# Layer-norm statistics of the fronts issued earlier, and the last cross attention begun beside the last attention half, its exponentials per head on ScalarE

### What does this kernel compute?

```python
x = x + L0_attn(layernorm(x))      # 16 heads of 16, ALiBi, causal softmax, output projection
x = x + L0_xattn(layernorm(x))     # 16 heads of 64, context of 77 rows
x = x + L0_ffn(layernorm(x))       # ternary weights, 8 bit activations, inner 1024
x = x + L1_attn(layernorm(x))      # gated attention of power 2, causal, 16 heads
x = x + L1_xattn(layernorm(x))     # 8 heads of 64, softmax over 77 context rows
x = x + L1_ffn(layernorm(x))       # blockwise FP4 rounding, inner 704

def xattn(x, context):
    scores = einsum('bhid,bhjd->bhij', heads(x @ Wq), heads(context @ Wk)) * D ** -0.5
    attn = softmax(scores, axis=-1)
    out = einsum('bhij,bhjd->bhid', attn, heads(context @ Wv))
    return merge(out) @ Wo + bo
```

### Which lines change?

The statistics of a front (`stats_a`) are a step of their own, put one head group ahead of the front, and a pause of the same modelled cost stands in their old place. For the last batch's second cross attention, `x_stats` computes the statistics by halves of four tiles, each right after the last group's attention half; its weights are loaded ahead of the last group, into the operand buffers that this group doesn't use and `xnT`; and its steps begin in the list at 0.98 of the last attention stream, which ends the preceding batch's dense steps at 1.05. There VectorE takes the row maxima and their negatives, and ScalarE takes each head's exponential straight from the bank, with the negated maximum as bias and the row sum as a second output. Some modelled costs change (`normalise`, `b_up`, `f_hscale`, the end of the output projection), and with them the order of the steps.

```diff
 def front_steps(l, b):
-    yield ("stats_a", l, b), LN_COST
+    yield ("pause",), LN_COST
...
-        yield ("normalise", n, half), 300
+        yield ("normalise", n, half), 345
...
         yield ("far", n, half), 600
+        if n == 2 * BATCH * NG - 1:
+            yield ("x_stats", 1, n // NG % BATCH, half * TPB, (half + 1) * TPB), 0
...
     if b + 1 < BATCH:
+        yield ("stats_a", *((0, b + 2) if b + 2 < BATCH else (1, 0))), 0
         yield from values_steps(0, b + 1)
...
-                          (out_projection_steps(b), OUT, 0.10, 0.80))
+                          (out_projection_steps(b), OUT, 0.10, 0.60))
...
     yield from merged((maxima_steps(0), MAXIMA, 0.40, 0.75), (values_steps(0, 0), VALUES, 0.0, 1.0))
+    yield ("stats_a", 0, 1), 0
...
+        if (b, g) == (BATCH - 1, NG - 1):
+            yield ("x_load", 1, b), 0
+            yield ("x_begin", 1, b), 0
         beside = [(powers_steps(n + g), POWERS, 0.0, 1.0)]
+        if g == 0 and b < BATCH - 1:
+            yield ("stats_a", 1, b + 1), 0
...
-            yield ("x_exp", l, b, t), 0
+            if is_last(l, b):
+                yield ("x_exps", l, b, t, 0), 0
+            else:
+                yield ("x_exp", l, b, t), 0
         elif stage == 4:
+            if is_last(l, b):
+                yield ("x_exps", l, b, t, 1), 0
             yield ("x_scale", l, b, t), 0
...
-            yield ("b_up", b, t, stage - 2), 560
+            yield ("b_up", b, t, stage - 2), 487
...
-                yield ("f_hscale", b, t), 348
+                yield ("f_hscale", b, t), 261
...
-    yield ("x_begin", l, b), START_COST
+    if not last:
+        yield ("x_begin", l, b), START_COST
...
-                                         (dense_steps(1, BATCH - 2), cross1 + ffn1, 0.0, 1.0))]
-    order += [step for step, _ in dense_steps(1, BATCH - 1)]
+                                         (dense_steps(1, BATCH - 2), cross1 + ffn1, 0.0, 1.05),
+                                         (dense_steps(1, BATCH - 1), cross1 + ffn1, 0.98, 1.7))]
...
+            def x_stats(l, b, first, end):
+                if l == 0:
+                    go.wait_ge(*empty("proj", b, end - 2))
+                else:
+                    go.wait_ge(x_powered, 2 * (b + 1) * NG - (2 - end // TPB))
+                layer_norm_stats(b, "c", first, end)
...
+                if is_last(l, b):
+                    e.tensor_scalar(mx[:, h0:h0 + n], mx[:, h0:h0 + n], -1.0, None, ALU.mult).then_inc(x_limits_made, 1)
+                    return
...
-                go.wait_ge(probs_x_expd, number + 1)
-                note(e.tensor_reduce(rs, pv_, op=ALU.add, axis=AX.X))
-                after()
+                if is_last(l, b):
+                    for part in range(len(GROUPS[l])):
+                        go.wait_ge(*empty("x_score", l, b, t, part))
+                else:
+                    go.wait_ge(probs_x_expd, number + 1)
+                    note(e.tensor_reduce(rs, pv_, op=ALU.add, axis=AX.X))
+                    after()
                 e.reciprocal(rs, rs).then_inc(sums_x_made, 1)
...
+            def x_exps(l, b, t, part):
+                bank = bank_of("x_score", l, b, t, part)
+                probs, limits, sums = (cross_mem[l, b][k][:, t % 2] for k in (4, 6, 7))
+                h0, n = GROUPS[l][part]
+                go.wait_ge(x_limits_made, len(GROUPS[l]) * t + part + 1)
+                if part == 0 and t >= 2:
+                    go.wait_ge(*full("x_pT", l, b, t - 2, (-(-XHEADS[l] * M // P) - 1) // TPB * TPB))
+                for h in range(h0, h0 + n):
+                    ex = e.activation(probs[:, h * M:(h + 1) * M], bank[:, (h - h0) * M:(h - h0 + 1) * M], ACT.Exp,
+                                      bias=limits[:, h:h + 1], accum_out=sums[:, h:h + 1])
+                ex.then_inc(scalar_emptied, 1)
```

More of the change, by code:

```diff
@@ L421, in pieces @@
             yield from ffn(t, stage - 11)
-    if (l, b) in ((0, 0), (0, 1), (0, 2), (1, BATCH - 1)):
+    if (l, b) in ((0, 0), (0, 1), (0, 2)):
         yield ("x_load", l, b), 0
-    yield ("x_begin", l, b), START_COST
+    if not last:
+        yield ("x_begin", l, b), START_COST
     if (l, b) == (1, 0):
@@ L427, in dense_steps @@
     if last:
-        yield from staged(NT, ((0, 0), (1, 1), (2, 2), (5, 3), (3, 2), (6, 3), (4, 2), (10, 3), (11, 5), (17, 9), (14, 7), (16, 8), (18, 9), (12, 5), (15, 7), (13, 6)), pieces)
+        yield from staged(NT, ((1, 1), (0, 0), (2, 2), (5, 3), (3, 2), (6, 3), (4, 2), (10, 3), (11, 5), (17, 9), (14, 7), (16, 8), (18, 9), (12, 5), (15, 7), (13, 6)), pieces)
     elif l:
@@ L444, in schedule @@
     opening = VALUES + EXPS + 2 * MAXIMA
-    cross0, cross1, weights0, weights1, weights_fp4, ffn0, ffn1 = 78000, 48000, 58000, 14962, 43800, 47000, 94000
+    cross0, cross1, weights0, weights1, weights_fp4, ffn0, ffn1 = 78000, 48000, 58000, 14969, 43800, 47000, 94000
     phases = [(chained(opening_steps(), first_layer_steps(0)), opening + round0,
@@ L456, in schedule @@
             phases.append((second_layer_steps(b), round1, dense_steps(1, b - 1), cross1 + ffn1))
-    order = [step for step, _ in merged((front_steps(0, 0), FRONT0, 0.0, 1.0), (fold_steps(0, 0, 3), 3 * FOLD, 0.0, 1.0))]
+    order = [("stats_a", 0, 0)] + [step for step, _ in merged((front_steps(0, 0), FRONT0, 0.0, 1.0), (fold_steps(0, 0, 3), 3 * FOLD, 0.0, 1.0))]
     order += [("load", 0), ("load", 1)] + [step for step, _ in fold_steps(0, 3, 3)]
@@ L461, in schedule @@
     order += [step for step, _ in merged((second_layer_steps(BATCH - 1), NG * POWERS, 0.0, 1.0),
-                                         (dense_steps(1, BATCH - 2), cross1 + ffn1, 0.0, 1.0))]
-    order += [step for step, _ in dense_steps(1, BATCH - 1)]
+                                         (dense_steps(1, BATCH - 2), cross1 + ffn1, 0.0, 1.05),
+                                         (dense_steps(1, BATCH - 1), cross1 + ffn1, 0.98, 1.7))]
+    for t in (0, TPB):
+        assert order.index(("x_stats", 1, BATCH - 1, t, t + TPB)) < order.index(("x_norm", 1, BATCH - 1, t))
     return [s for s in order if s[0] != "pause"]
@@ L486, in emptied_fill @@
         return (*step[:3], 0) if step[3] + 2 >= -(-FF1 // P) else None
+    if kind == "x_exps":
+        return ("x_score", *step[1:])
+    if kind == "x_score" and is_last(*step[1:3]):
+        return None
     return step if kind in FILLS_A_BANK and kind != "qk" else None
@@ L513, in emptied_by @@
         return "vector" if squared_by_vector(*step[2:]) else "scalar"
+    if step[0] == "x_score" and is_last(*step[1:3]):
+        return "scalar"
     return "scalar" if step[0] in EMPTIED_BY_ACT else "vector"
@@ L541, in __init__ @@
                 self.result[step] = results
-            elif kind == "qk" or done and kind != "cut":
+            elif kind in ("qk", "x_score") or done and kind not in ("cut", "x_exps"):
                 results += 1
-                self.result[done or step] = results
+                self.result[step if kind == "x_score" else done or step] = results
             if done:
@@ L598, in build @@
         mask_qk, mask_kq = sb("mask_qk", [P, HALF], BF16), sb("mask_kq", [P, TPB, P], BF16)
-        operands = sb("operands", [P, 4, HG * T], BF16)
-        SQ, SK = [[operands[:, 2 * k + i, :].rearrange("p (h t) -> p h t", h=HG) for i in range(2)] for k in range(2)]
+        SQ = [sb(f"SQ{i}", [P, HG, T], BF16) for i in range(2)]
+        SK = [sb(f"SK{i}", [P, HG, T], BF16) for i in range(2)]
         V_all = sb("V", [P, NT, H * VD + STRIP - VD])
@@ L622, in build @@
         tern_scale = sb("tern_scale", [P, 3])
-        stats_mem = {s: (sb(f"ln_stats_{s}", [P, NT, 6]), sb(f"ln_mv_{s}", [P, NT, 2]), sb(f"ln_y_{s}", [P, NT]),
-                         sb(f"ln_t_{s}", [P, NT]), sb(f"ln_v_{s}", [P, NT])) for s in "ab"}
+        ln_stats, ln_t, ln_v = sb("ln_stats", [P, NT, 6]), sb("ln_t", [P, NT]), sb("ln_v", [P, NT])
+        stats_mem = {s: (ln_stats, sb(f"ln_mv_{s}", [P, NT, 2]), sb(f"ln_y_{s}", [P, NT]), ln_t, ln_v) for s in "abc"}
         xn_a = [sb(f"xn_a{i}", [P, 2, C]) for i in range(2)]
@@ L648, in build, with cross_carved @@
             ([2, 2, P], F32), ([2, 2, P], F32), ([2, C], F32), ([2, C], F32), ([4, 4 * M], F32), ([4, 2, C], F32))
-        def cross_carved(l, arena):
+        def cross_carved(l, first, second, rest):
             rows = XHEADS[l] * M
[L651 to L657, removed]
+            shapes = ([([CC, rows], F32), ([2, CC, P], F32), ([C], F32)], [([-(-rows // P), C], F32)],
+                      [([2, rows], F32), ([-(-rows // P), P], F32), ([2, XHEADS[l]], F32), ([2, XHEADS[l]], F32)])
+            if first is rest:
+                A, xT, bias, VO, *others = carve(*shapes[0], *shapes[1], *shapes[2], arena=first)
+            else:
+                (A, xT, bias), (VO,), others = [carve(*s, arena=m) for s, m in zip(shapes, (first, second, rest))]
+            return A, VO, xT, bias, *others
```

(37 more changed lines are left out.)

### What did one profiled run look like?

One profiled execution on the slowest core, in us unless ns is written; L12 is line 12 of the kernel. 1 busy time (PEld: TensorE's weight loads), 2 busy tenths in 40 slices (PEclk: granted clock), 3 DMA queues, 4 the chain that ended last, 5 costly groups with the idle time before them and its releaser, 6 DMA issues. The chain is left out here.

```text
span 2806.2 us, 41837 instructions
## 1 busy us (share of the span) xinstructions
PE 2307.5 (82%) x15458; PEld 1361.7 (49%) x15518; DVE 1951.4 (70%) x4986; ACT 1392.2 (50%) x2697; POOL 671.7 (24%) x844
## 2 busy tenths in 40 slices
PE   7897789978899677788778877888988799889777
PEld 4443345535455333445345444554555455555455
DVE  2754676687577987677856678677766786677687
ACT  4355343435434433334555567645764566656421
POOL 0010012000021011220023322334533444445222
PEclk9798899979999987899899888998999999989999
DMA  6545221202412112312121121312121222110100
GB/s 181 119 108 130 49 70 39 51 23 66 125 29 57 33 32 56 97 25 47 25 63 31 41 47 34 80 34 49 32 53 30 50 53 51 31 35 9 28 1 15
DMA packets 102670, 149.62 MB, mean 53 GB/s; under 512 B 11962, under 2 KB 90146, under 8 KB 95842
## 3 DMA queue, kind: packets, MB, share of 16 engines
q1 hardware_dynamic: 102466, 146.94, 22.5%
HBM read 97.88 MB, written 49.02 MB: 52 GB/s over the span
## 5 line engine op out<-in xcount | busy, mean ns | idle before, releaser
L1876 ACT ACTIVATE prob<-bank 128x512 f32<-128x512 f32 x576 | 323.8, 601 | 346.1 <-PE bank L973 187.9
L1914 ACT ACTIVATE prob<-prob 128x512 f32<-128x512 f32 x576 | 342.5, 632 | 130.1 <-DVE prob L1476 129.2
L1422 DVE CUSTOM_DVE_ANT_0 bank<-bank,mask_qk 128x128 f32<-128x128 f32 (+3 forms) x512 | 244.3, 505 | 94.5 <-PE bank L956 93.8
L2132 POOL TENSOR_TENSOR prob<-prob,Y 128x256 f32<-128x256 f32 (+1 forms) x320 | 213.0, 676 | 304.9 <-ACT prob L1914 301.2
L956 PE MATMUL bank<-operands 102*128 102x512 bf16 (+3 forms) x768 | 218.0, 358 | 74.6 <-DVE row_max L1422 14.0
L973 PE MATMUL bank<-operands 105*128 105x512 bf16 (+3 forms) x768 | 227.6, 344 | 32.4 <-DVE row_max L1426 9.8
L1193 PE MATMUL bank<-arena 128*128 128x256 f32 (+2 forms) x880 | 241.0, 399 | 8.9 <-ACT arena L2004 8.6
L1164 PE MATMUL bank<-arena 128*128 128x385 f32 (+2 forms) x576 | 225.1, 516 | 6.6 <-ACT arena L1811 3.4
L1476 DVE TENSOR_SCALAR prob<-bank 128x512 int32<-128x512 int32 x288 | 192.5, 681 | 45.8 <-PE bank L1043 45.1
L1043 PE MATMUL bank<-operands 96*128 96x512 bf16 (+3 forms) x768 | 190.7, 339 | 28.9 <-DVE arena L1640 9.4
L1249 PE MATMUL bank<-arena 128*128 128x352 f32 x512 | 187.8, 498 | 15.7 <-ACT arena L1811 11.0
(11 more groups left out here) (218 smaller groups left out, 4480.7 us busy)
## 6 DMA issues: line engine op xcount, KB each, us to landing
qk_dram<-qk_parts SPq DMA_DIRECT2D x128, 192.0 KB, 2.8
operands<-qk_dram SPq DMA_DIRECT2D x64, 384.0 KB
operands<-qk_dram SPq DMA_DIRECT2D x64, 256.0 KB
operands<-qk_dram SPq DMA_DIRECT2D x64, 128.0 KB
A_dram<-arena SPq DMA_DIRECT2D x48, 154.0 KB
VO_dram<-arena SPq DMA_DIRECT2D x48, 154.0 KB
arena<-A_dram SPq DMA_DIRECT2D x4, 1232.0 KB, 12.5
arena<-VO_dram SPq DMA_DIRECT2D x4, 1152.0 KB
```

Of the source, the lines that this page charges most:

```text
L1422: masked = e.tensor_tensor_reduce(bank[:, 0:width], bank[:, 0:width], mask_qk[:, HALF - width:HALF], 1.0, NEG, ALU.add, ALU.max, to)
L1876: e.activation(prob[number % NPROB][:, :], bank[:, :], ACT.Exp).then_inc(scalar_emptied, 1)
L1914: e.activation(pr, pr, ACT.Square, bias=EPS_POW / 2, scale=0.5).then_inc(squared, 1)
L2132: e.tensor_tensor(mine, mine, factors, ALU.mult).then_inc(diag_decayed, 1)
```

### How fast was the old version?

| | before |
|---|---|
| median of three runs | 2806.18 us |
| profiled execution, its own time | 2807.52 us |
| its span | 2806.2 us |
| mean granted TensorE clock | 0.919 |
| TensorE matmul busy | 2307.5 us (82%) |
| VectorE busy | 1951.4 us (70%) |
| ScalarE busy | 1392.2 us (50%) |
| GpSimd busy | 671.7 us (24%) |

### What was expected?

It took TensorE (busy 82%) and VectorE (70%) to wait, where the change acts, for VectorE's long dependent chains. The sum was 2806 - 12 (fronts) - 15 (tail), costs at zero, = 2779 us, range 2763 to 2797.

### Did it help?

Change in run time: -0.43%.

The changed kernel took 2795.88 us in the median of five runs (2789.88 to 2796.62), the kernel before 2809.05 us beside it (five runs, 2805.13 to 2812.7): a ratio of 0.9957, 95% interval 0.9942 to 0.9973, so 8 to 16 us faster where 27 us were forecast.

What follows compares the result with a forecast made beforehand.

Steps and rivals of the forecast that it cites:

- The fronts' term: At seven fronts' first norms: 5.85 us blocks leave, 41 us of VectorE time done elsewhere; 12 us taken as gained.
- a quarter to a third of the 41 us: Share of the VectorE time moved from ahead of seven fronts' first norms that was taken as gained: 12 us.
- The costs' term: Changed step costs (f_hscale, b_up, output projection) reorder three streams everywhere; put at zero, ten microseconds either way.
- The tail's term: From 2646 to 2806 us: 11 us less VectorE work and 7 us of hole closed; of these 18 us, 15 expected.
- the hole ahead of the first tile: TensorE's idle 8.09 us before the last block's first normalised tile: most of it closes, 7 us gained.
- pace-setter: From 2646 to 2806 us VectorE, busy nine tenths of nearly every 20 us slice but the last, sets the pace.
- room: In the tail ScalarE, busy 3 to 5 us of every 20, can take 64 short exponentials for eight long ones.
- The sign changes: Sixteen added to VectorE's work in the tail, priced like the tiny operations at 0.17 us, 2.7 us in all.
- The strongest way to the other side: Moved statistics stall the softmax stream by their full 41 us, new order costs ten more: near 2818 us; slower 0.05.

### Why was the prediction right in its direction and wrong in its size?

Forecast were 2779 us (2763 to 2797) and a gain of 27 us; measured were 2795.88 us and a gain of 13.2 us. The time lies inside the range, near its slow end. Of the three terms of the sum, one had the wrong sign, one was put at nothing and was the largest, and one was too large. The direction held, and the time fell inside the range, only as these errors partly cancelled, and that is luck: the two parts that the prediction gave a gain add to a loss of 6.0 us when each is timed by itself (14.7 - 8.7), and what makes the change faster is the part put at nothing.

**The main cause.** The change is three changes, and the gain is half of what was forecast because one of the three is a loss. Taken by themselves, beside runs of the kernel before, the last cross attention's part brings 8.7 us, the changed step costs bring 18.9 us, and moving the fronts' statistics costs 14.7 us. These add to 12.9 us, each known to 3 to 6 us only. With the statistics put back and all else kept the kernel took 2781.12 us, 22.8 us faster than before and by the ratios some 10 us faster than with the whole change.

**The fronts' term (12 us gained): wrong in sign.** The prediction took a quarter to a third of the 41 us that leave the heads of the fronts as gained, and named the full stall only as its way to the other side. The 5.85 us blocks did leave, and with them moved alone TensorE's wait for normalised tiles fell from 40.6 to 29.7 us. But the gain became a wait for the next thing, the cross attention's first weights, which had been landing behind the old wait: such waits rose from 1.6 to 20.3 us. In the whole change, at the first of these fronts, 8.89 us for the tile became 3.03 us for the tile and 4.97 us for the weights. And the block's new place in layer 0, the boundary between two batches, had no slack. At the first boundary it delayed VectorE's rounding of the ternary weights, whose store stood ahead of the next group's operand load in SyncE's order. Counted from the attention update ahead of it, that load was issued 5.8 us later, the length of the block, and TensorE waited 8.98 us instead of 3.16. The clock behind the wait added little: in the ten microseconds from where TensorE starts again the granted clock was 0.58 instead of 0.66. In the whole change this wait was 5.24 us; with the statistics put back it was gone and TensorE started there at 336.0 instead of 343.5 us. At the other two boundaries TensorE waited 3.17 and 5.72 us for dense work of VectorE, and of GpSimd behind VectorE, that the block had pushed back. With the statistics moved alone, the stretches around the three boundaries of layer 0 grew by 6.2, 4.2 and 6.8 us in one pair of traces. With the three later blocks of layer 1 left in place, the kernel was still 10.9 us slower than before. Those three blocks make waits of up to 8.5 us in the attention, but leaving them in place changed the time by 3.8 us with overlapping intervals, so their part is not shown.

**The step that failed:** a quarter to a third of the 41 us was taken as gained, with no row for the share. The prediction said that the moved block delays something else, but priced only the wait that ends; it neither asked what else was due at the same point nor looked at the place to which the work goes. In place of 12 us gained the runs showed 14.7 us lost. A row of the kernel before showed a wait at the new place already: TensorE waited 3.16 us for operands right behind where the block was put.

**The costs' term (0 us, ten either way): 18.9 us in truth.** Each changed cost only shifts the order of steps, and the prediction put them at nothing without a row. This is the larger miss, beyond its own ten microseconds. One of them was readable: ending the output projection at 0.60 instead of 0.80 of its window fills that same wait for operands. With it alone the kernel was 8.1 us faster (3 to 11); in its trace, which is 12.3 us ahead at the end, 6.1 us lie at the first boundary, where the wait is gone and the granted clock in the ten microseconds from the group's first matmul is 1.00 instead of 0.66. Which of the other costs (normalise, b_up, f_hscale, and 7 in 14962 of one stream) bring the rest, about 11 us, stays open. In the one trace of the costs alone the largest single gain, 8.4 us, lies between the first and the second boundary, and the projection's end has 1.8 us there.

**The tail's term (15 us): right in its mechanism, too large.** Alone it gave 8.7 us (5 to 11). The gains that the prediction listed came nearly in full where it placed them: the hole ahead of the first tile went from 8.09 to 1.45 us, and the stretch from the last attention update to the end from 166 to 152 us, with VectorE's busy time in it down from 129.8 to 115.0. What the sum put at nothing is the price of overlap. The tiles started beside the attention made its last group longer, from 62.7 us (2577.1 to 2639.8) to 72.5 us (2570.2 to 2642.7); the two other kernels with this part have 72.5 and 73.0 us, and those without it 62.3 to 62.7. Against that the groups ahead of it, from 2437 us on, took 8.6 us less, as some of the dense work is now placed behind the attention's end; with the changed costs alone they took 5.0 us less. In the trace with this part alone the three stretches add to a gain of 12.8 us; why the median has only 8.7 isn't shown, but that trace was already 5.4 us behind before its first step that differs.

Two prices within the term were off as well. VectorE was not the pace-setter that the prediction read off the trace: it was busy nine tenths only from 2700 us on, and 13.16, 15.56 and 17.00 us in the three slices of 20 us from 2640 to 2700, where 12 of the 16 subtractions stood. And ScalarE was credited with room but not with latency. Each head's exponential takes 0.335 us and its row sum is read by an instruction of 0.216 us; heads start 0.30 us apart, so a tile's eight take 2.4 us where one exponential took 0.72, and VectorE waited 13.3 us for them in all, where it had waited 3.4. The sign changes cost 5.9 us and not the 2.7 that was reckoned, at 0.367 us each. What these waits cost in time is not shown: no run has the overlap with one exponential per tile, or the exponentials per head without the overlap.

The Trainium skill, in "ScalarE: Activation LUTs", section "What ACT_TABLE_LOAD costs", gives an activation with a per-partition bias 280 ns and 0.833 ns per element; an estimate from that page is 344 ns for 77 elements, of which 280 don't depend on the length. The trace has 335 ns, so it agrees.

**The strongest way to the other side** (2818 us, moved statistics stalling other streams) had the right kind of mechanism for the fronts, moved work that stalls others, but not its place or size. It named the softmax; at the boundaries of layer 0 the weights' rounding and the dense work were what stalled. It took the full 41 us; moved alone the fronts' statistics cost 14.7 us (2822.66 us). And its own terms, 2806 + 41 + 10 - 15, add to 2842 us and not to 2818, so that 2822.66 stands near its number is chance. The whole change is faster than before all the same because the costs and the last cross attention's part gain more than that.

### What carries over to other kernels?

Before work is moved off a wait, read what lands next at both places: at the old one, the next releaser (here the weights' transfer) caps the gain; at the new one, a row in which the main engine already waits says that there is no slack to fill. When work is moved beside other work, price how much longer that gets (here the last attention group, by 10 us). On a queue that several streams share in order, a delay of one stream's store is a delay of the other's load. When a change is a bundle, time its parts alone: here -8.7, +14.7 and -18.9 us made a sum that looked like one modest success.

### What did the runs show that had not been expected?

- Constants that only reorder the steps moved the time by 18.9 us (0.9906 to 0.9946 of before), in the medians more than either of the parts that were meant to.
- At one boundary a short wait of TensorE cost about as much again behind it, and a long one little more than the short one. There its idle times of 0 (projection ended early), 3.16 and 8.98 us were followed by granted clocks of 1.00, 0.66 and 0.58 in the ten microseconds from its next matmul. An estimate from these: 0, 3.4 and 4.2 us lost to the clock.
- A wait that is taken away can come back whole as the next one. With the fronts' statistics moved alone, TensorE waited 10.9 us less for the tiles and 18.7 us more for weights that are due at the same place.
- Stretches whose order of steps doesn't differ can drift. With the last cross attention's part alone, the order on VectorE is that of before up to 2382 us (some tiles lie elsewhere in memory), and yet its profiled execution (2803.56 us, slower than its median of 2799.22) was 5.4 us behind at 2369 us and 8.7 us at 2087. Whether that is scatter or the placement is not shown. A milestone of a single pair of traces is good to several microseconds only; on such a pair the tail seemed to be the whole gain.
